# Plain fp32 down groups in the first batch, ScalarE for the down halves, a raw ring of five and a warmed-up TensorE

## The edit

In batch one, down groups 0 to 7 multiply the raw fp32 down weights with the unsplit hidden in plain fp32: two matmuls a group instead of six rounded ones. No h_hi and h_lo are made for them. Down groups run two units behind in this batch; groups 0 and 1 stand together behind unit 1. The down high parts are made by ScalarE instead of VectorE. The raw weights have five slots, and a load into a used slot also waits for the down groups of the expert in it. Expert 1's gate and up parts are loaded ahead of the down parts of experts 0 and 1. The two gating rows are loaded as one row into one partition and spread over all partitions by a matmul with ones, instead of two loads with broadcast. Nine matmuls of ones run on TensorE before the first unit. The later batches compute as before. Edits that only move names or one setup step by a unit are left out below.

```diff
@@ constants
+RAW_SLOTS = 5
+PLAIN = 8
...
@@ SBUF
-        fs_bc = sb("fs_bc", B * E)
-        pr_bc = sb("pr_bc", B)
+        side_row = sb("side_row", B * NE)
...
+        place["at"] = chain_end
+        w_raw_fourth = sb("w_raw_fourth", 3 * F)
+        place["at"] = chain_end + JT * B * P * 4
+        w_raw_fifth = sb("w_raw_fifth", 3 * F)
...
@@ def raw_part
-            if e % 3 == 2:
-                return w_raw_third[:, first * F:last * F]
-            return w_raw[:, (e % 3 * 3 + first) * F:(e % 3 * 3 + last) * F]
+            slot = e % RAW_SLOTS
+            if slot >= 2:
+                return (w_raw_third, w_raw_fourth, w_raw_fifth)[slot - 2][:, first * F:last * F]
+            return w_raw[:, (slot * 3 + first) * F:(slot * 3 + last) * F]
...
@@ SyncE
             def load_expert(e):
-                if e >= 3:
-                    sp.wait_ge(w_lo_done, e - 2)
-                    sp.wait_ge(wd_lo_pool, e - 2)
+                old = e - RAW_SLOTS
+                if old >= 0:
+                    sp.wait_ge(w_lo_done, old + 1)
+                    sp.wait_ge(wd_lo_pool, old + 1)
+                    sp.wait_ge(down_done, 2 * old + 2)
                 sp.dma_start(raw_part(e, 0, 3), experts[e]).then_inc(ld_w[e], 16)
-            for kind, done in enumerate((ld_gate0, ld_up0, ld_w[0])):
+            for kind, done in enumerate((ld_gate0, ld_up0)):
                 sp.dma_start(w_raw[:, kind * F:(kind + 1) * F], experts[0, :, kind * F:(kind + 1) * F]).then_inc(done, 16)
-            sp.dma_start(fs_bc[:, :], fside.broadcast_to((P, B * E))).then_inc(ld_coef, 16)
-            sp.dma_start(pr_bc[:, :], prob.broadcast_to((P, B))).then_inc(ld_coef, 16)
-            load_expert(1)
+            sp.dma_start(side_row[0:1, :], side).then_inc(ld_coef, 16)
+            sp.dma_start(raw_part(1, 0, 2), experts[1, :, 0:2 * F]).then_inc(ld_gu1, 16)
+            for e in range(2):
+                sp.dma_start(raw_part(e, 2, 3), experts[e, :, 2 * F:3 * F]).then_inc(ld_w[e], 16)
             load_expert(2)
+            load_expert(3)
             sp.dma_start(p_raw[:, :], proj[:, 0:SPLIT]).then_inc(ld_proj, 16)
             sp.dma_start(projw[:, :], proj[:, SPLIT:SPLIT + WEND]).then_inc(ld_const, 16)
-            load_expert(3)
...
@@ GpSimd
-            for e in range(NE):
-                for kind, hi_ready, done in ((1, w_hi_done, w_lo_pool), (2, wd_hi_done, wd_lo_pool)):
-                    pool.wait_ge(hi_ready, e + 1)
-                    a = (e * 3 + kind) * F
-                    nc.gpsimd.tensor_tensor(w_lo[:, a:a + F], raw_part(e, kind, kind + 1),
-                                            w_hi[:, a:a + F].bitcast(F32), ALU.subtract).then_inc(done, 1)
+            def weight_low(e, kind, hi_ready, done):
+                pool.wait_ge(hi_ready, e + 1)
+                a = (e * 3 + kind) * F
+                nc.gpsimd.tensor_tensor(w_lo[:, a:a + F], raw_part(e, kind, kind + 1),
+                                        w_hi[:, a:a + F].bitcast(F32), ALU.subtract).then_inc(done, 1)
+            for e in range(NE + 1):
+                if e < NE:
+                    weight_low(e, 1, w_hi_done, w_lo_pool)
+                if e >= 1:
+                    weight_low(e - 1, 2, wd_hi_done, wd_lo_pool)
...
@@ ScalarE
-                act.wait_ge(ld_gate0 if e == 0 else ld_w[e], 16)
+                act.wait_ge((ld_gate0, ld_gu1)[e] if e < 2 else ld_w[e], 16)
                 nc.scalar.activation(w_hi[:, e * 3 * F:(e * 3 + 1) * F], raw_part(e, 0, 1),
                                      ACT.Copy).then_inc(gate_hi_done, 1)
             def split_up(e):
-                act.wait_ge(ld_up0 if e == 0 else ld_w[e], 16)
+                act.wait_ge((ld_up0, ld_gu1)[e] if e < 2 else ld_w[e], 16)
                 nc.scalar.activation(w_hi[:, (e * 3 + 1) * F:(e * 3 + 2) * F], raw_part(e, 1, 2),
                                      ACT.Copy).then_inc(w_hi_done, 1)
+            def split_down(e):
+                act.wait_ge(ld_w[e], 16)
+                nc.scalar.activation(w_hi[:, (e * 3 + 2) * F:(e * 3 + 3) * F], raw_part(e, 2, 3),
+                                     ACT.Copy).then_inc(wd_hi_done, 1)
...
-                        if n >= SLOTS or not first:
-                            act.wait_ge(lo_done, b * UNITS + n - SLOTS + 1)
+                        if first and n >= SLOTS:
+                            act.wait_ge(down_done, n - SLOTS + 1)
+                        if not first:
+                            act.wait_ge(lo_done, b * UNITS + n - SLOTS + 1 - PLAIN)
...
-                    if n >= 1 and not last and not ahead and (first or n - 1 not in HIGH_DVE):
+                    if n >= 1 and not last and not ahead and (n - 1 >= PLAIN if first else n - 1 not in HIGH_DVE):
                         h_high(b * UNITS, n - 1)
                     if n == 0 and not first:
                         h_high((b - 1) * UNITS, UNITS - 1)
                     if first:
-                        if n % 2 == 0 and n // 2 + 1 < NE:
+                        if n == 1:
+                            split_gate(1)
+                            split_up(1)
+                        if n % 2 == 0 and 1 <= n // 2 < NE - 1:
                             split_gate(n // 2 + 1)
-                        if n == 0:
-                            split_up(1)
-                        if n % 2 == 1 and (n + 3) // 2 < NE:
+                        if n == 2:
+                            split_up(2)
+                            split_down(0)
+                        if n == 4:
+                            split_down(2)
+                        if n % 2 == 1 and 1 <= n // 2 < NE - 2:
                             split_up((n + 3) // 2)
-                        if n == 5:
+                        if n == 3:
+                            split_down(1)
+                        if n % 2 == 1 and n >= 5 and (n + 1) // 2 < NE:
+                            split_down((n + 1) // 2)
+                        if n == 6:
                             act.wait_ge(ld_proj, 16)
...
@@ VectorE
-            def down_high(e):
-                dve.wait_ge(ld_w[e], 16)
-                a = (e * 3 + 2) * F
-                vec.tensor_copy(w_hi[:, a:a + F], raw_part(e, 2, 3)).then_inc(wd_hi_done, 1)
...
             def h_low(done, m):
-                dve.wait_ge(hi_done, done + m + 1)
+                dve.wait_ge(hi_done, done + m + 1 - PLAIN)
...
-                        if n >= 1 and not last:
+                        if n >= 1 and not last and (not first or n - 1 >= PLAIN):
                             h_low(b * UNITS, n - 1)
...
-                    if first and n % 2 == 0 and n // 2 + 1 < NE:
+                    if first and n == 1:
+                        gate_low(1)
+                    if first and n % 2 == 0 and 1 <= n // 2 < NE - 1:
                         gate_low(n // 2 + 1)
-                    if first and n % 2 == 1 and (n + 1) // 2 < NE:
-                        down_high((n + 1) // 2)
                     if first:
                         setup(n)
             split_x(0)
             gate_low(0)
-            down_high(0)
-            dve.wait_ge(ld_coef, 32)
+            dve.wait_ge(coef_ready, 1)
             co = coef[:, :].rearrange("p (b e) -> p b e", e=NE)
-            step(vec.tensor_scalar(itf[:, :], pr_bc[:, :], -1.0, 1.0, ALU.mult, ALU.add))
-            step(vec.tensor_tensor(co[:, :, 0:E], fs_bc[:, :].rearrange("p (b e) -> p b e", e=E),
+            step(vec.tensor_scalar(itf[:, :], side_p[:, B * E:B * NE], -1.0, 1.0, ALU.mult, ALU.add))
+            step(vec.tensor_tensor(co[:, :, 0:E], side_p[:, 0:B * E].rearrange("p (b e) -> p b e", e=E),
                                    itf[:, :].unsqueeze(2).broadcast_to((P, B, E)), ALU.mult))
-            step(vec.tensor_copy(co[:, :, E:NE], pr_bc[:, :].unsqueeze(2)))
+            step(vec.tensor_copy(co[:, :, E:NE], side_p[:, B * E:B * NE].unsqueeze(2)))
...
@@ TensorE
+            def down_plain(m):
+                e, half = m // 2, m % 2
+                pe.wait_ge(ld_w[e], 16)
+                pe.wait_ge(h_done, m + 1)
+                s = (m % SLOTS) * 2 * T
+                for c in range(2):
+                    at = (2 * half + c) * P
+                    last = mmul(acc[:, 0:T], raw_part(e, 2, 3)[:, at:at + P], hidden[:, s + c * T:s + (c + 1) * T],
+                                start=(m == 0 and c == 0), stop=False)
+                last.then_inc(down_done, 1)
             def down(before, b, m, first=False):
                 e, half = m // 2, m % 2
-                pe.wait_ge(lo_done, before + m + 1)
-                if first and half == 0:
+                pe.wait_ge(lo_done, before + m + 1 - PLAIN)
+                if first:
                     pe.wait_ge(wd_lo_pool, e + 1)
...
-                    if n >= LAG and not last:
-                        down(b * UNITS, b, n - LAG, first)
-                    if n == UNITS - 1 and not last:
-                        down(b * UNITS, b, UNITS - LAG, first)
```

(48 more changed lines are left out.)

## What the kernel has to compute

```python
h = hidden_states                                     # (8, 256, 128)
g = jnp.einsum('bsd,edf->ebsf', h, Wg)                # 8 experts, F = 512
u = jnp.einsum('bsd,edf->ebsf', h, Wu)
expert_outs = jnp.einsum('ebsf,efd->ebsd', jax.nn.silu(g) * u, Wd)
expert_output = jnp.einsum('be,ebsd->bsd', gating_probs, expert_outs)
shared = jnp.einsum('bsf,fd->bsd', jax.nn.silu(h @ Sg) * (h @ Su), Sd)
cond = (1.0 - sg) * expert_output + sg * shared       # sg: one value per batch
...
x = x + retention(cond)                               # q, k, v, decay, norm, gate, output
x = x + ffn(cond2(x, itok))                           # pooling, attention, routed experts, norms
```

## Baseline

| what | value |
|---|---|
| time, median of 3 runs (lowest to highest) | 617.26 us (616.61 to 618.84) |
| the profiled execution: its time, its span | 617.76 us, 616.0 us |
| busy share of the span: TensorE, VectorE, ScalarE, GpSimd | 91%, 82%, 46%, 44% |
| 0 to 11 us: busy TensorE, VectorE, ScalarE, GpSimd | 5.15, 5.01, 5.56, 3.01 us |
| 11 to 35 us: the same | 20.07, 23.69, 16.63, 13.65 us |
| 35 to 62 us: the same | 20.55, 26.20, 13.17, 15.31 us |
| granted TensorE clock in these three stretches | 1.00, 1.00, 0.94 |
| first matmul; first gate matmul of the second batch | 4.95 us; 57.44 us |

### Its profile

The page is one execution under the profiler, slowest core; times in us unless marked ns, Lnnn a source line. Parts: engine busy times, 40 slices in busy tenths (PEclk is TensorE's granted clock), DMA queues, the critical chain, the costliest instruction groups (busy, mean ns, idle before and its releaser), DMA issues.

```text
span 616.0 us, 10957 instructions
## 1 busy us (share of the span) xinstructions
PE 559.2 (91%) x3862; PEld 496.0 (81%) x3862; DVE 502.1 (82%) x923; ACT 284.4 (46%) x526; POOL 271.9 (44%) x237
## 2 busy tenths in 40 slices
PE   6886999999999999999999999989877779998993
PEld 5786988989998998999899889979654657666762
DVE  5999888797888878878887888888574998887475
ACT  6673536535553644465365445536312024543441
POOL 3555123031514324271543438172674657849222
PEclk9998999999999999999999999999797997998998
DMA  8830000100100110111012011102470000000001
GB/s 279 290 127 0 2 0 19 43 1 15 40 22 0 34 61 0 32 45 34 0 51 77 0 43 42 51 0 60 149 313 1 0 1 1 1 1 1 1 18 52
DMA packets 17575, 29.33 MB, mean 48 GB/s; under 512 B 1664, under 2 KB 12168, under 8 KB 17552
## 3 DMA queue, kind: packets, MB, share of 16 engines
q1 hardware_dynamic: 17552, 29.04, 13.7%
HBM read 23.40 MB, written 5.64 MB: 47 GB/s over the span
## 4 chain that ended last, share of the span: by engine, by line
PE 50%; DVE 31%; issue 11%; POOL 5%; ACT 1%; DMA 1%; SPq 0%; DVEq 0%; ACTq 0%; POOLq 0%
DVE h_lo L944 5%; DVE state L986 4%; PE pu L295 4%; PE pu L297 4%; PE pu L296 4%; PE pg L295 4%; POOL state L491 4%; PE acc L295 3%; PE pg L297 3%; PE pg L296 3%; PE acc L296 3%; PE acc L297 3%; DVE hidden L959 3%; DVE kv L994 2%; DVE atn L1110 2%
## 5 line engine op out<-in xcount | busy, mean ns | idle before, releaser
L959 DVE SCALAR_TENSOR_TENSOR hidden<-hidden,coef,pu 128x512 f32<-128x512 f32 x144 | 106.0, 739 | 46.1 <-PE pu L297 29.3
L771 ACT ACTIVATE hidden<-pg 128x512 f32<-128x512 f32 x144 | 85.2, 597 | 112.9 <-PE pg L297 102.0
L944 DVE TENSOR_TENSOR h_lo<-hidden,h_hi 128x512 fp32r<-128x512 f32 x144 | 133.3, 927 | 1.5 <-DVE lnT L1005 0.2
L491 POOL TENSOR_TENSOR state<-state,qT 128x512 f32<-128x512 f32 x31 | 43.2, 1395 | 140.0 <-DVE state L986 140.0
L707 ACT ACTIVATE h_hi<-hidden 128x512 fp32r<-128x512 f32 x130 | 81.5, 627 | 44.9 <-DVE hidden L959 44.9
L295 PE MATMUL acc<-h_hi,w_hi 128*128 128x256 f32 x288 | 84.6, 294 | 4.3 <-DVE h_lo L944 4.3
L297 PE MATMUL acc<-h_hi,w_lo 128*128 128x256 f32 x288 | 81.5, 283 | 0.0
L296 PE MATMUL acc<-h_lo,w_hi 128*128 128x256 f32 x288 | 81.5, 283 | 0.0
L295 PE MATMUL pg<-x_hi,w_hi 128*128 (+1 forms) x270 | 81.2, 301 | 0.0
L295 PE MATMUL pu<-x_hi,w_hi 128*128 (+1 forms) x270 | 78.2, 290 | 0.5 <-DVE hidden L959 0.5
L297 PE MATMUL pg<-x_hi,w_lo 128*128 (+1 forms) x270 | 76.8, 285 | 0.0
(11 more groups left out here) (229 smaller groups left out, 1279.4 us busy)
## 6 DMA issues: line engine op xcount, KB each, us to landing
w_raw<-experts SPq DMA_DIRECT2D x5, 768.0 KB, 5.8
qkvp_scratch<-stage SPq DMA_DIRECT2D x7, 512.0 KB, 2.6
att<-qkvp_scratch SPq DMA_DIRECT2D x2, 1792.0 KB, 11.7
w_raw_third<-experts SPq DMA_DIRECT2D x3, 768.0 KB, 6.8
kq<-qkvp_scratch SPq DMA_DIRECT2D x2, 768.0 KB, 5.0
kq<-qkvp_scratch SPq DMA_DIRECT2D x2, 640.0 KB, 4.3
x_sb<-xT SPq DMA_DIRECT2D x9, 128.0 KB, 2.7
kq<-qkvp_scratch SPq DMA_DIRECT2D x2, 512.0 KB, 3.7
```

The lines of the kernel that those rows point to most:

```text
L491: nc.gpsimd.tensor_tensor(s, s, qT[:, :].unsqueeze(1).broadcast_to((P, 2, T)), ALU.mult).then_inc(qs_done, 1)
L771: nc.scalar.activation(hidden[:, s:s + 2 * T], pg[n % 2][:, :], ACT.Silu).then_inc(silu_done, 1)
L944: vec.tensor_tensor(h_lo[:, s:s + 2 * T], hidden[:, s:s + 2 * T], h_hi[:, s:s + 2 * T].bitcast(F32), ALU.subtract).then_inc(lo_done, 1)
L959: vec.scalar_tensor_tensor(out=hidden[:, s:s + 2 * T], in0=hidden[:, s:s + 2 * T], scalar=coef[:, bass.ds(b * NE + n // 2, 1)], in1=pu[n % ...
```

## Timing with the edit

Change in run time: -0.84%.

| | before | after |
|---|---|---|
| median of 20 runs each (lowest to highest) | 618.43 us (615.62 to 622.33) | 613.64 us (611.39 to 616.65) |
| profiled execution: time, span | 617.76 us, 616.0 us | 612.51 us, 610.7 us |
| first c_hi of the retention chain (end of batch one) | 64.50 us | 58.49 us |

The ratio after to before is 0.9916 (95% interval 0.9897 to 0.9935): 5.2 us less, 4.0 to 6.4. The 5.3 us between the two spans all lie in batch one, which ends 6.0 us earlier; from c_hi on, the same work takes 552.2 us after (610.7 - 58.49) and 551.5 before, a difference within the spread of the runs.

What follows compares the result with a forecast made beforehand. The prediction took VectorE to bound batch one and TensorE the later batches; 5.4 us up to unit 10 plus 1.2 us behind it gave 6.6 us less, 610.7 us, between 607.0 and 614.2 us.

Steps and rivals of the forecast that it cites:

- VectorE bounds batch one, and the plain groups hand units 0 to 9 to TensorE: Batch one: VectorE, busy 49.9 of 51 us, sets the pace; some 9 us of its work leave the first ten units.
- A plain group costs 0.86 us and a unit 2.3 us: Units 0 to 9: plain down group 4 x 0.215 = 0.86 us, with gate and up 2.3 us a unit.
- Unit 10's hidden at 29.5 us, 5.4 us sooner: Batch one up to unit 10: its hidden comes at about 29.5 us instead of 34.86, 5.4 us less.
- The start was as forecast: Start of batch one: unit 2 put at about 11 us again, with down groups 0 and 1 in front of it.
- the copies cost nothing on ScalarE: Batch one, ScalarE: no cost, as eight h_hi copies leave it and nine weight copies come.
- the strongest way to the other side: Batch one: closer down groups, ScalarE's extra copies and longer start return the gain as waits; 618 us; no separate chance given.
- The second half 1.2 us shorter, by three copies: Batch one from unit 10's hidden: VectorE needs the same 26 us, less three copies, about 1.2 us.
- Sum 6.6 us, 610.7 us: Whole kernel: 5.4 + 1.2 = 6.6 us less, all from batch one, giving 610.7 us.
- the forecast counted 0.6 for each: VectorE in batch one: all nine w_hi copies go, about 0.6 us each.

## Looking back

### Why the prediction was right

The main cause of the 5.2 us less (ratio 0.9916, 0.9897 to 0.9935) is the eight plain fp32 down groups: they take eight h_lo subtractions out of the stretch where VectorE set the pace of batch one. Two pairs of kernels that differ in these groups show it. With the new start, the new loads and the down halves by VectorE, adding the plain groups (and setting all down groups two units behind instead of three) brought hidden of unit 10 from 35.38 to 30.70 us and the first c_hi, the end of batch one, from 64.47 to 60.67 us; the ratio went from 0.9997 to 0.9950, with intervals that just overlap. Without them VectorE was busy for 21.00 of the 21 us from 14 to 35 us, with them TensorE for 15.96 of the 16 us from 14 to 30. Added alone, with the ring, to the kernel before, they brought hidden of batch two's first unit from 61.88 to 58.92 us. Taken out of the changed kernel they cost it everything (1.0039), but there VectorE once waited 5.55 us, as the down halves come late in the new order and TensorE's clock fell to 0.50 behind the pause, so that figure is no measure of VectorE's work.

They were not enough by themselves. Plain groups and ring alone measured 1.0000 (0.9968 to 1.0033), start, loads and ring alone 0.9997 (0.9967 to 1.0026), plain groups, start and loads 0.9950 (0.9916 to 0.9984). At c_hi these three won 1.5, 0.0 and 3.8 us, the whole change 6.0. At hidden of batch two they won 3.0, 1.5 and 5.3 us, the whole change 6.1; at hidden of unit 10 the first won 2.6 us, the second lost 0.5 and the third won 4.2, so what start, loads and ring win alone comes behind the stretch of the plain groups. The 1.4 us lost between the two marks are TensorE's clock: in each of these three kernels TensorE stood still for 2.3 to 2.4 us at the end of batch one, waiting for h_lo, and then worked at a granted clock down to 0.50 to 0.55 in places, and from hidden to c_hi took 4.0 to 4.1 us; in the changed kernel the clock stayed at 1.00 there and it took 2.7. With the down halves by VectorE, 15 matmuls start 0.21 instead of 0.12 us apart there, 15 x 0.09 = 1.4 us. The kernel before had such a fall too (0.50 from 58 to 60 us, behind a pause of 1.82 us), but VectorE was busy for 1.93 of these 2 us, so nothing waited for the slower matmuls. The Trainium skill, TensorE: Matmul & The Clock Gate, Part 1, states that the throttled clock is the default and that activity releases it; these rows agree in so far as the clock fell behind a pause and rose again under work. No run here tells why a pause of 2.6 us at 50.5 us of the changed kernel left the clock alone while these shorter ones did not.

Point by point:

- VectorE bounds batch one, and the plain groups hand units 0 to 9 to TensorE: right. VectorE was busy 10.75 of 19 us from 11 to 30 us after, TensorE 17.51, and what TensorE lacks there is one wait of 1.49 us (third point).
- A plain group costs 0.86 us and a unit 2.3 us: right, 0.86 us and 2.29 us (units 4 to 10 in 13.76 us). A plain matmul is thus worth 0.43 / 0.12 = 3.6 rounded ones. The Trainium skill, FP8 and Floating Point Precision, TensorE Precision Notes, says of true fp32 that it takes four passes through the array; the trace, at 3.6, is near that.
- Unit 10's hidden at 29.5 us, 5.4 us sooner: this step was mis-sized, it came at 31.25, 3.6 us sooner. The start was as forecast (unit 2's first matmul at 10.98 us). What was left out is the order on GpSimd: it makes the down low half of expert zero ahead of the up low half of expert two, and with the copies on ScalarE that half comes late, so unit 4's up matmuls stood until 16.88 us. With the up halves one place further ahead, units 2 to 10 took 16.93 instead of 18.38 us, 1.45 us of the 1.75 us that were missing; in its profiled execution that order lost more later, when the down halves came late to the split groups (c_hi at 64.30). That the copies cost nothing on ScalarE was therefore right for its busy time and wrong for their place. It is a part of what the prediction named as the strongest way to the other side (extra copies on ScalarE that give the gain back as waits).
- The second half 1.2 us shorter, by three copies: it was 2.5 us shorter (from unit 10's hidden to the h_lo ahead of batch two 25.7 us before, 54.47 - 31.25 = 23.2 after). Of the rest, about 0.75 us is in the small steps of units 13 to 17, which sum up to 8.98 us before and 8.23 after: the last three take 0.22 to 0.23 us each instead of 1.07 to 1.20, because GpSimd's mask work had ended at 52.55 us, while others of these steps met GpSimd more often than before. The remaining 0.6 us is in the lengths of other steps: behind unit 10 VectorE's gate low halves took 2.05 instead of 3.14 us and x_lo 0.86 instead of 1.08, h_lo 7.33 instead of 6.79, 0.8 us less together. The work in them is the same: an h_lo or a gate low half takes 0.68 us alone and up to 1.8 beside a GpSimd instruction. Start, loads and ring alone, with all copies on VectorE, already made this half 2.05 us shorter (24.97 instead of 27.02 us from hidden of unit 10 to hidden of batch two), by one low half of 0.68 instead of 1.78 us and one setup step of 0.17 instead of 1.22. No term of the forecast stood for this, so it was luck.
- Sum 6.6 us, 610.7 us: batch one gave 6.0 us by the profile and the time 5.2, 613.64 us. The two wrong sizes, 1.8 us too much ahead of unit 10 and 1.3 too little behind it, nearly cancel, so that the sum came as near as it did is in part luck.
- Warm-up: I had given it no term. Without it c_hi came 0.58 us later and matmuls started 0.22 instead of 0.12 us apart until 8.3 us; by time (0.9948, 0.9915 to 0.9982) it can't be told from the changed kernel. Nor does it work each time: in the execution with the up halves further ahead the nine matmuls of ones ran, and matmuls still started 0.21 us apart until 9.3 us.
- The move of the copies to ScalarE was worth 0.74 us at hidden of batch two and 2.2 us at c_hi, the difference being the fall of the clock; 0.47 us of the 0.74 is the later start of the one execution that was profiled with the copies on VectorE. By time, 0.9950 against 0.9916, the intervals overlap. The nine copies took 4.8 us before the change (six of 0.6 us and three of 0.42), where the forecast counted 0.6 for each; its sum uses only three of them.

What stays open: whether the clock falls in most executions of the kernels in which one profile shows it. The times fit it and don't prove it. No kernel ran the plain groups three units behind. With all groups split and two units behind, c_hi came at 65.87 us, so the shorter distance alone is not the gain; what it adds to the plain form is not shown.

### What to carry to other kernels

Where the engine that splits operands sets the pace, a plain fp32 product on an engine that waits can be the cheaper form, even if it costs that engine more (0.86 us against 0.72 a group here): price it by what the slow engine loses, in the stretch where it is slow. Count with the order as well as the busy time when work moves between engines: in-order queues behind it (GpSimd here) wait for its new place. And a gain on one engine can turn into a pause and a lower clock on TensorE right behind it, so read the granted clock at the point where the won time should arrive.

### What the runs showed of the hardware

Steps of 128x8 elements on VectorE took 0.16 to 0.23 us alone and 1.0 to 1.3 us while a GpSimd instruction ran; those beside the mask products of the changed kernel, which ran until 52.55 us, ended within 0.04 us of a product's end (50.23 against 50.21 us, 51.34 against 51.32). The Trainium skill, SBUF — State Buffer, Who interferes with whom, says that the pair of ports that both engines use is an exclusive lock; the pattern agrees.

In the kernel without the warm-up matmuls started 0.22 us apart until 8.3 us, the pace of the lower clock level, while the column of the granted clock reads 1.00 there. The same holds for the execution with the up halves further ahead, 0.21 us apart until 9.3 us at a column of 1.00. At the start of an execution the pace is the better witness.
